# Decoder layer on one core: new orders of the steps on four engines

## The diff under test

The lists of TensorE, VectorE, ScalarE and GpSimd are replaced by other orders of the same steps, and the steps on TensorE take other PSUM banks. The waits follow from the lists. One wait is other than before: the first vk waits for the step zv, which fills vkey, instead of for the step zero, which fills nat. The list of the stores is as it was.

```diff
 C_LEN = C_HEAD + D
 
 PE_ORDER = """
-rb.0.0@0 xt.0.0@1 qkv.0.0@2 qkv.0.1@3 wc.0.0@4 xt.1.0@5 cdft.0.0@6 qkv.1.0@7 qkv.1.1@1 cproj.0.0@0 xt.2.0@2 xt.3.0@4
-cdft.1.0@5 vtr.0.0@6 score.0.0@3,0,2,4 qkv.2.0@7 qkv.2.1@5 cproj.1.0@1 score.1.0@6,3,0,2 flip.0.0@4 flip.0.1@1 qkv.3.0@7
-flip.0.2@4 qkv.3.1@5 flip.0.3@1 vtr.1.0@6 cdft.2.0@4 pv.0.0@3 flip.1.0@1 score.2.0@6,0,2,7 cproj.2.0@4 vt2.0.0@3 flip.1.1@1
-vtr.2.0@5 wo.0.0@6 flip.1.2@3 cdft.3.0@1 flip.1.3@0 score.3.0@6,5,3,2 pv.1.0@7 dft.0.0@0 flip.2.0@1 flip.2.1@4 qp.0.0@7
-vt2.1.0@0 flip.2.2@6 vtr.3.0@1 flip.2.3@5 corr.0.0@7,3 flip.3.0@1 cproj.3.0@2 flip.3.1@4 flip.3.2@0 pv.2.0@6 wo.1.0@3
-flip.3.3@7 pv.3.0@5 ov.0.0@1 vt2.2.0@4 y2.0.0@0 dft.1.0@2 vt2.3.0@3 wo.2.0@7 qp.1.0@6 wo.3.0@1 xt3.0.0@5 corr.1.0@4,0
-gate.0.0@2 up.0.0@3 up.0.1@7 up.0.2@6 up.0.3@1 up.0.4@5 up.0.5@2 up.0.6@3 up.0.7@0 down.0.0@4 down.0.1@7 down.0.2@6 ov.1.0@1
-dft.2.0@5 dft.3.0@2 y2.1.0@4 down.0.3@3 qp.2.0@7 qp.3.0@6 down.0.4@0 xt3.1.0@1 corr.2.0@5,2 gate.1.0@4 corr.3.0@3,7 up.1.0@1
-up.1.1@6 up.1.2@0 up.1.3@4 up.1.4@2 up.1.5@5 up.1.6@1 up.1.7@6 down.0.5@0 down.0.6@3 down.0.7@7 down.1.0@4 down.1.1@0
...
-down.2.4@6 gate.3.0@2 up.3.0@0 up.3.1@4 up.3.2@1 up.3.3@3 up.3.4@7 up.3.5@5 up.3.6@6 up.3.7@2 down.2.5@0 down.2.6@4
-down.2.7@1 down.3.0@0 down.3.1@3 down.3.2@4 down.3.3@1 down.3.4@7 down.3.5@0 down.3.6@5 down.3.7@3
+rb.0.0@0 xt.0.0@1 xt.1.0@2 qkv.0.0@1 xt.2.0@2 wc.0.0@0 qkv.0.1@3 qkv.1.0@4 cdft.0.0@5 xt.3.0@3 qkv.1.1@2 score.0.0@0,5,1,6
+vtr.0.0@4 cdft.1.0@7 qkv.2.0@0 cproj.0.0@1 qkv.2.1@4 flip.0.0@6 score.1.0@1,5,2,3 flip.0.1@0 flip.0.2@7 flip.0.3@4
+cproj.1.0@1 pv.0.0@4 qkv.3.0@2 vtr.1.0@3 qkv.3.1@5 flip.1.0@4 vt2.0.0@3 flip.1.1@1 wo.0.0@3 score.2.0@4,5,2,7 vtr.2.0@0
+cdft.2.0@6 flip.1.2@4 cdft.3.0@0 dft.0.0@3 flip.1.3@5 vtr.3.0@2 qp.0.0@3 pv.1.0@5 corr.0.0@3,6 flip.2.0@7 flip.2.1@5
+score.3.0@0,2,4,1 vt2.1.0@3 flip.2.2@6 flip.2.3@7 wo.1.0@3 cproj.2.0@5 pv.2.0@7 ov.0.0@4 cproj.3.0@5 y2.0.0@4 vt2.2.0@7
+dft.1.0@2 flip.3.0@1 flip.3.1@3 qp.1.0@2 wo.2.0@7 flip.3.2@1 xt3.0.0@4 flip.3.3@6 corr.1.0@3,2 gate.0.0@4 up.0.0@7 up.0.1@4
+up.0.2@1 up.0.3@6 up.0.4@2 dft.2.0@3 up.0.5@0 pv.3.0@4 ov.1.0@3 qp.2.0@6 down.0.0@1 down.0.1@5 vt2.3.0@3 up.0.6@4 y2.1.0@7
+wo.3.0@6 down.0.2@1 corr.2.0@7,5 down.0.3@4 xt3.1.0@6 up.0.7@0 down.0.4@2 dft.3.0@5 down.0.5@1 gate.1.0@6 qp.3.0@0 up.1.0@5
+up.1.1@7 up.1.2@4 ov.2.0@3 corr.3.0@6,2 y2.2.0@3 up.1.3@7 down.0.6@4 down.0.7@0 down.1.0@5 up.1.4@1 xt3.2.0@7 up.1.5@2
...
+up.2.7@7 up.3.0@5 down.2.3@3 up.3.1@2 up.3.2@6 down.2.4@7 down.2.5@0 down.2.6@5 down.2.7@7 up.3.3@2 up.3.4@6 down.3.0@0
+down.3.1@6 down.3.2@7 up.3.5@0 down.3.3@2 up.3.6@5 down.3.4@0 up.3.7@5 down.3.5@2 down.3.6@7 down.3.7@5
 """
 
 DVE_ORDER = """
-st1.0.0 st1.1.0 st1.2.0 nat.0.0 st1.3.0 ft.0.0 nat.0.1 ft.0.1 nat.1.0 nat.1.1 ft.1.0 ft.1.1 smax.0.0 smax.0.1 smax.0.2
-smax.0.3 nat.2.0 nat.2.1 ft.2.0 smax.1.0 ft.2.1 smax.1.1 nat.3.0 pvt.0.0 nat.3.1 val.0.0 smax.1.2 smax.1.3 ft.3.0 x1.0.0
-ft.3.1 st2.0.0 smax.2.0 smax.2.1 smax.2.2 smax.2.3 pvt.1.0 val.1.0 smax.3.0 prod.0.0 smax.3.1 smax.3.2 top.0.0 smax.3.3
-hit.0.0 w8.0.0 x1.1.0 pvt.2.0 st2.1.0 val.2.0 pvt.3.0 val.3.0 x2.0.0 st3.0.0 x1.2.0 prod.1.0 x1.3.0 st2.2.0 st2.3.0 top.1.0
-ga.0.0 hit.1.0 w8.1.0 gg.0.0 mac.0.0 mac.0.1 mac.0.2 x2.1.0 st3.1.0 mac.0.3 prod.2.0 prod.3.0 mac.0.4 top.2.0 ga.1.0 hit.2.0
-top.3.0 gg.1.0 w8.2.0 hit.3.0 w8.3.0 mac.0.5 mac.0.6 mac.0.7 mac.1.0 mac.1.1 mac.1.2 mac.1.3 x2.2.0 st3.2.0 mac.1.4 mac.1.5
...
+st1.0.0 st1.1.0 st1.2.0 st1.3.0 nat.0.0 ft.0.0 nat.0.1 ft.0.1 nat.1.0 nat.1.1 ft.1.0 smax.0.0 smax.0.1 ft.1.1 smax.0.2
+smax.0.3 nat.2.0 nat.2.1 ft.2.0 ft.2.1 smax.1.0 pvt.0.0 smax.1.1 val.0.0 nat.3.0 nat.3.1 smax.1.2 x1.0.0 smax.1.3 st2.0.0
+ft.3.0 ft.3.1 smax.2.0 smax.2.1 smax.2.2 prod.0.0 smax.2.3 pvt.1.0 top.0.0 val.1.0 hit.0.0 w8.0.0 x1.1.0 smax.3.0 st2.1.0
+smax.3.1 pvt.2.0 val.2.0 smax.3.2 x2.0.0 smax.3.3 st3.0.0 prod.1.0 x1.2.0 st2.2.0 top.1.0 hit.1.0 w8.1.0 ga.0.0 pvt.3.0
+val.3.0 gg.0.0 prod.2.0 mac.0.0 mac.0.1 x2.1.0 st3.1.0 x1.3.0 st2.3.0 top.2.0 mac.0.2 hit.2.0 w8.2.0 mac.0.3 prod.3.0
+mac.0.4 ga.1.0 x2.2.0 mac.0.5 st3.2.0 top.3.0 gg.1.0 mac.0.6 mac.0.7 mac.1.0 hit.3.0 w8.3.0 mac.1.1 mac.1.2 mac.1.3 x2.3.0
...
+mac.2.7 mac.3.0 mac.3.1 mac.3.2 mac.3.3 mac.3.4 mac.3.5 mac.3.6 mac.3.7
 """
 
 ACT_ORDER = """
-xc.0.0 xte.0.0 rbe.0.0 xc.1.0 xc.2.0 wce.0.0 xte.1.0 xc.3.0 cde.0.0 whi.0.0 cpe.0.0 xte.2.0 xte.3.0 cde.1.0 vk.0.0 whi.0.1
-sev.0.0 sev.0.1 sev.0.2 sev.0.3 whi.0.2 cpe.1.0 whi.0.3 exp.0.0 exp.0.1 sev.1.0 exp.0.2 sev.1.1 exp.0.3 vk.1.0 sev.1.2
...
+xc.0.0 xc.1.0 xte.0.0 rbe.0.0 xte.1.0 xc.2.0 xte.2.0 xc.3.0 whi.0.0 cde.0.0 wce.0.0 xte.3.0 whi.0.1 sev.0.0 sev.0.1 sev.0.2
+vk.0.0 sev.0.3 cpe.0.0 cde.1.0 whi.0.2 whi.0.3 exp.0.0 sev.1.0 exp.0.1 exp.0.2 exp.0.3 sev.1.1 sev.1.2 sev.1.3 vk.1.0
...
+sq.3.1 rel.3.3 rel.3.4 sq.3.2 sq.3.3 rel.3.5 sq.3.4 rel.3.6 sq.3.5 sq.3.6 rel.3.7 sq.3.7
 """
 
 POOL_ORDER = """
-zero.0.0 zv.0.0 rs1.0.0 rs1.1.0 rs1.2.0 xb.0.0 rs1.3.0 wlo.0.0 wlo.0.1 psub.0.0 psub.0.1 psub.0.2 psub.0.3 wlo.0.2 psub.1.0
...
+rs1.0.0 zero.0.0 rs1.1.0 rs1.2.0 zv.0.0 xb.0.0 rs1.3.0 wlo.0.0 psub.0.0 psub.0.1 psub.0.2 psub.0.3 wlo.0.1 psub.1.0 psub.1.1
+psub.1.2 rs2.0.0 psub.1.3 psub.2.0 psub.2.1 psub.2.2 wlo.0.2 psub.2.3 wlo.0.3 mix.0.0 rs2.1.0 psub.3.0 psub.3.1 psub.3.2
+psub.3.3 rs3.0.0 xlo.0.0 rs2.2.0 mix.1.0 gs.0.0 rs2.3.0 xlo.1.0 rs3.1.0 mix.2.0 gs.1.0 xlo.2.0 mix.3.0 rs3.2.0 gs.2.0
...
@@ -403,7 +403,7 @@
                 if name == "vk":
                     act.wait_ge(full["vtr"], NTH[("vtr", a, 0)])
                     if a == 0:
-                        act.wait_ge(done["zero"], 1)
+                        act.wait_ge(done["zv"], 1)
                     if a >= 2:
                         act.wait_ge(full["pv"], NTH[("pv", a - 2, 0)])
                     for half in range(2):
```

More of the change, by code:

```diff
@@ L59 @@
-down.1.2@3 ov.2.0@7 ov.3.0@2 down.1.3@4 y2.2.0@5 down.1.4@0 down.1.5@1 down.1.6@3 xt3.2.0@7 y2.3.0@6 down.1.7@4 gate.2.0@5
-up.2.0@2 up.2.1@0 up.2.2@1 up.2.3@3 up.2.4@7 up.2.5@6 up.2.6@4 up.2.7@5 down.2.0@2 down.2.1@0 down.2.2@1 xt3.3.0@3 down.2.3@7
-down.2.4@6 gate.3.0@2 up.3.0@0 up.3.1@4 up.3.2@1 up.3.3@3 up.3.4@7 up.3.5@5 up.3.6@6 up.3.7@2 down.2.5@0 down.2.6@4
-down.2.7@1 down.3.0@0 down.3.1@3 down.3.2@4 down.3.3@1 down.3.4@7 down.3.5@0 down.3.6@5 down.3.7@3
+rb.0.0@0 xt.0.0@1 xt.1.0@2 qkv.0.0@1 xt.2.0@2 wc.0.0@0 qkv.0.1@3 qkv.1.0@4 cdft.0.0@5 xt.3.0@3 qkv.1.1@2 score.0.0@0,5,1,6
@@ new lines @@
+up.0.2@1 up.0.3@6 up.0.4@2 dft.2.0@3 up.0.5@0 pv.3.0@4 ov.1.0@3 qp.2.0@6 down.0.0@1 down.0.1@5 vt2.3.0@3 up.0.6@4 y2.1.0@7
+wo.3.0@6 down.0.2@1 corr.2.0@7,5 down.0.3@4 xt3.1.0@6 up.0.7@0 down.0.4@2 dft.3.0@5 down.0.5@1 gate.1.0@6 qp.3.0@0 up.1.0@5
+up.1.1@7 up.1.2@4 ov.2.0@3 corr.3.0@6,2 y2.2.0@3 up.1.3@7 down.0.6@4 down.0.7@0 down.1.0@5 up.1.4@1 xt3.2.0@7 up.1.5@2
+down.1.1@1 up.1.6@4 down.1.2@5 gate.2.0@2 up.1.7@4 down.1.3@0 up.2.0@1 ov.3.0@5 down.1.4@4 up.2.1@2 down.1.5@0 y2.3.0@1
+down.1.6@5 up.2.2@7 down.1.7@2 up.2.3@6 up.2.4@3 xt3.3.0@7 down.2.0@6 up.2.5@5 down.2.1@2 up.2.6@3 down.2.2@6 gate.3.0@5
@@ L69 @@
-hit.0.0 w8.0.0 x1.1.0 pvt.2.0 st2.1.0 val.2.0 pvt.3.0 val.3.0 x2.0.0 st3.0.0 x1.2.0 prod.1.0 x1.3.0 st2.2.0 st2.3.0 top.1.0
-ga.0.0 hit.1.0 w8.1.0 gg.0.0 mac.0.0 mac.0.1 mac.0.2 x2.1.0 st3.1.0 mac.0.3 prod.2.0 prod.3.0 mac.0.4 top.2.0 ga.1.0 hit.2.0
-top.3.0 gg.1.0 w8.2.0 hit.3.0 w8.3.0 mac.0.5 mac.0.6 mac.0.7 mac.1.0 mac.1.1 mac.1.2 mac.1.3 x2.2.0 st3.2.0 mac.1.4 mac.1.5
-mac.1.6 x2.3.0 st3.3.0 mac.1.7 ga.2.0 gg.2.0 mac.2.0 mac.2.1 mac.2.2 mac.2.3 mac.2.4 ga.3.0 gg.3.0 mac.2.5 mac.2.6 mac.2.7
@@ L73 @@
-mac.3.0 mac.3.1 mac.3.2 mac.3.3 mac.3.4 mac.3.5 mac.3.6 mac.3.7
+st1.0.0 st1.1.0 st1.2.0 st1.3.0 nat.0.0 ft.0.0 nat.0.1 ft.0.1 nat.1.0 nat.1.1 ft.1.0 smax.0.0 smax.0.1 ft.1.1 smax.0.2
+smax.0.3 nat.2.0 nat.2.1 ft.2.0 ft.2.1 smax.1.0 pvt.0.0 smax.1.1 val.0.0 nat.3.0 nat.3.1 smax.1.2 x1.0.0 smax.1.3 st2.0.0
+ft.3.0 ft.3.1 smax.2.0 smax.2.1 smax.2.2 prod.0.0 smax.2.3 pvt.1.0 top.0.0 val.1.0 hit.0.0 w8.0.0 x1.1.0 smax.3.0 st2.1.0
+smax.3.1 pvt.2.0 val.2.0 smax.3.2 x2.0.0 smax.3.3 st3.0.0 prod.1.0 x1.2.0 st2.2.0 top.1.0 hit.1.0 w8.1.0 ga.0.0 pvt.3.0
@@ L74 @@
+val.3.0 gg.0.0 prod.2.0 mac.0.0 mac.0.1 x2.1.0 st3.1.0 x1.3.0 st2.3.0 top.2.0 mac.0.2 hit.2.0 w8.2.0 mac.0.3 prod.3.0
+mac.0.4 ga.1.0 x2.2.0 mac.0.5 st3.2.0 top.3.0 gg.1.0 mac.0.6 mac.0.7 mac.1.0 hit.3.0 w8.3.0 mac.1.1 mac.1.2 mac.1.3 x2.3.0
+mac.1.4 ga.2.0 st3.3.0 gg.2.0 mac.1.5 mac.1.6 mac.1.7 mac.2.0 ga.3.0 mac.2.1 mac.2.2 mac.2.3 mac.2.4 mac.2.5 gg.3.0 mac.2.6
+mac.2.7 mac.3.0 mac.3.1 mac.3.2 mac.3.3 mac.3.4 mac.3.5 mac.3.6 mac.3.7
 """
 ACT_ORDER = """
-xc.0.0 xte.0.0 rbe.0.0 xc.1.0 xc.2.0 wce.0.0 xte.1.0 xc.3.0 cde.0.0 whi.0.0 cpe.0.0 xte.2.0 xte.3.0 cde.1.0 vk.0.0 whi.0.1
@@ new lines @@
+vk.0.0 sev.0.3 cpe.0.0 cde.1.0 whi.0.2 whi.0.3 exp.0.0 sev.1.0 exp.0.1 exp.0.2 exp.0.3 sev.1.1 sev.1.2 sev.1.3 vk.1.0
+cpe.1.0 vte.0.0 exp.1.0 exp.1.1 sev.2.0 vk.2.0 xs.0.0 sev.2.1 sev.2.2 dfe.0.0 exp.1.2 exp.1.3 sev.2.3 cde.2.0 vk.3.0 cde.3.0
```

(15 more changed lines are left out.)

## The program it belongs to

```python
def attn(x, Wqkv, bqkv, Wo, bo):                 # 16 heads of 8
    qkv = (x @ Wqkv.T + bqkv).reshape(B, H, S, 3 * hd)
    q, k, v = jnp.split(qkv, 3, axis=-1)
    scores = jnp.einsum('bhsd,bhtd->bhst', q, k) / math.sqrt(hd)
    vals = jnp.einsum('bhst,bhtd->bhsd', jax.nn.softmax(scores, axis=-1), v)
    return vals.reshape(B, S, D) @ Wo.T + bo

def xattn(queries, keys, values, wq, wk, wv, wo):
    Q, K, V = ...                                # projections, as (B, H, Dh, L)
    corr = irfft(rfft(Q) * conj(rfft(K)), n=Lv)
    top_vals, top_idx = jax.lax.top_k(corr, 4)
    w = jax.nn.softmax(top_vals, axis=-1)
    for i in range(4):
        out = out + w[..., i, None] * take_along_axis(V, (t - top_idx[..., i]) % Dh, axis=2)
    return out.transpose(0, 2, 1, 3).reshape(Bv, Lv, D) @ wo

def moe(xf, gate_w, w_up, w_down, expert_bias):  # 8 experts, hidden 256
    scores = jax.nn.sigmoid(xf @ gate_w.T)
    _, sel = jax.lax.top_k(scores + expert_bias, 2)
    for e in range(8):
        w_t = sum(where(sel == e, scores at sel, 0))
        out += square(relu((xf * w_t[:, None]) @ w_up[e].T)) @ w_down[e].T

x = x + attn(layernorm(x), ...)
x = x + xattn(layernorm(x), ctx, ctx, ...)
x = x + moe(layernorm(x), ...)
```

## Where the time went without the edit

| what | value |
|---|---|
| time, three runs | 124.0, 125.15, 125.38 us; median 125.15 us |
| profiled execution, span | 122.6 us |
| TensorE busy | 108.5 us, 88% |
| TensorE busy, 60 to 110 us | 50.0 us of 50 |
| VectorE busy | 85.7 us, 70% |
| ScalarE busy | 80.7 us, 66% |
| GpSimd busy | 50.1 us, 41% |
| chain that ended last, TensorE's share | 75%; down (L839) 24%, up (L828) 19% |
| granted TensorE clock | full in all slices |

### One profiled run, no edit

How to read it: one execution, slowest core, us unless ns; L and a number is a source line. 1 busy time by engine, 2 the same in 40 slices (tenths; PEclk the granted TensorE clock), 3 DMA queues, 4 the chain that set the end, 5 groups by cost and what they waited for, 6 DMA issues and landing times.

```text
span 122.6 us, 4137 instructions
## 1 busy us (share of the span) xinstructions
PE 108.5 (88%) x1580; PEld 97.9 (80%) x1580; DVE 85.7 (70%) x328; ACT 80.7 (66%) x191; POOL 50.1 (41%) x81
## 2 busy tenths in 40 slices
PE   0469999996984989788999999999999999999990
PEld 0126787785973977567999989999999999999990
DVE  0427999899492999999974499988487236506761
ACT  0374699792792797266799774249966969708940
POOL 8868519993349374444850042054036002100000
PEclk9999999999999999999999999999999999999999
DMA  3999600000000000000000000001001000000101
GB/s 89 263 360 368 269 11 5 0 5 11 0 5 0 5 0 8 0 5 0 0 0 8 0 0 3 5 0 43 0 3 48 0 0 0 5 0 0 43 0 43
DMA packets 4868, 4.92 MB, mean 40 GB/s; under 512 B 497, under 2 KB 4337, under 8 KB 4722
## 3 DMA queue, kind: packets, MB, share of 16 engines
q1 hardware_dynamic: 3568, 3.74, 8.8%
q10 hardware_dynamic: 1282, 0.94, 2.9%
HBM read 4.15 MB, written 0.52 MB: 38 GB/s over the span
## 4 chain that ended last, share of the span: by engine, by line
PE 75%; DVE 6%; issue 6%; ACT 5%; ACTq 3%; POOL 2%; DVEq 0%
PE ps L839 24%; PE ps L828 19%; PE ps L692 6%; PE ps L721 5%; PE ps L788 3%; PE ps L731 2%; PE ps L769 2%; PE ps L747 2%; PE ps L817 1%; PE ps L797 1%; ACT praw L396 1%; PE ps L711 1%; POOL mixT L317 1%; PE ps L777 1%; PE ps L702 1%
## 5 line engine op out<-in xcount | busy, mean ns | idle before, releaser
L651 DVE SCALAR_TENSOR_TENSOR x<-ps,w,x 128x128 f32<-128x128 f32 x64 | 19.2, 344 | 16.5 <-PE ps L839 16.5
L839 PE MATMUL ps<-wdn_sb,hid 128*128 128x128 f32 x256 | 30.6, 276 | 0.0
L839 PEld LDWEIGHTS ps<-wdn_sb,hid 128*128 128x128 f32 x256 | 29.5, 192 | 0.3 <-ACT hid L475 0.2
L475 ACT ACTIVATE hid<-rel 128x512 f32<-128x512 f32 x32 | 19.7, 630 | 10.0 <-PE ps L839 9.8
L469 ACT ACTIVATE rel<-ps 128x512 f32<-128x512 f32 x32 | 18.2, 592 | 2.6 <-PE ps L828 1.7
L310 POOL TENSOR_TENSOR praw<-praw,negm 128x512 f32<-128x512 f32 x16 | 16.4, 1044 | 6.4 <-DVE negm L539 6.3
L828 PE MATMUL ps<-xhi,whi 128*128 128x256 f32 x64 | 18.4, 288 | 0.0
L828 PE MATMUL ps<-xhi,wlo 128*128 128x256 f32 x64 | 18.0, 281 | 0.0
L828 PE MATMUL ps<-xlo,whi 128*128 128x256 f32 x64 | 18.0, 281 | 0.0
L828 PEld LDWEIGHTS ps<-xhi,whi 128*128 128x128 f32 x64 | 12.0, 188 | 0.1
L828 PEld LDWEIGHTS ps<-xlo,whi 128*128 128x128 f32 x64 | 12.1, 188 | 0.0
(11 more groups left out here) (104 smaller groups left out, 196.9 us busy)
## 6 DMA issues: line engine op xcount, KB each, us to landing
wup_sb<-w_up SPq DMA_DIRECT2D x2, 512.0 KB, 8.3
wdn_sb<-w_down SPq DMA_DIRECT2D x1, 1024.0 KB, 10.1
c_sb<-ctxt SPq DMA_DIRECT2D x4, 128.0 KB, 5.2
out<-x SPq DMA_DIRECT2D x4, 128.0 KB, 1.8
x_sb<-x SPq DMA_DIRECT2D x3, 128.0 KB, 4.7
con<-consts ACTq DMA_DIRECT2D x1, 264.0 KB, 5.6
wmid_sb<-w_mid ACTq DMA_DIRECT2D x2, 128.0 KB, 4.7
wa_sb<-w_cen SPq DMA_DIRECT2D x1, 192.0 KB, 3.2
```

Of the source, the lines that this page charges most:

```text
L475: nc.scalar.activation(hid[:, u % 3, :], rel[:, u % 3, :], ACT.Square).then_inc(done["sq"], 1)
L651: nc.vector.scalar_tensor_tensor(x12[:, 2 * a + t, :], psum("down", a, e)[:, D * t:D * (t + 1)], w2[:, a, t, e:e + 1], x12[:, 2 * a + t, : ...
L839: last = mm(y_ps[:, D * t:D * (t + 1)], hid[:, u % 3, 2 * P * half + P * t:2 * P * half + P * (t + 1)], wdn_sb[:, e, half, :], start=(half ...
```

## On the chip

New time over old: 0.968, so faster.

| what | before | after |
|---|---|---|
| time, median of four runs | 125.12 us | 121.02 us (120.8 to 121.19) |
| ratio, 95% interval | | 0.968 (0.9623 to 0.9736) |
| span of the profiled execution | 122.6 us | 119.0 us |
| TensorE busy | 108.5 us | 108.9 us |
| TensorE idle, 20 to 60 us | 5.5 us | 2.0 us |

A forecast was written before the change was run, and what follows sets the result against it. It took TensorE to set the pace, nearly full from 60 us but idle for 5.5 us between 20 and 60 us; recovering half, some 2.7 us, with the tail unchanged, gave 122.5 us, range 119.0 to 126.0 us.

The forecast's parts named there:

- the place and the sum: TensorE idle from 20 to 60 us, 5.5 us in all: half, some 2.7 us, was expected to go, giving 122.5 us.
- The new start: VectorE takes the fourth st1 ahead of nat.0.0: 0.47 us and the aggregation behind it leave the first feat tiles' way.
- the reason for the idle time: TensorE before the first expert matmuls at 58.69 us: said to lack ready work, as in 1.80 us at 37.13 us.
- chunk 0 earlier and expert steps filling gaps: TensorE: chunk 0's product and up.0 come earlier; up and down steps fill gaps while chunks 2 and 3 are in attention.
- chunk 0's lead: Chunk 0's correlation product, at 42.20 us before, was expected 3 to 4 us earlier, and up.0 with it.
- The rival that did not come: Late chunks' ov, y2, xt3, corr between expert steps: a dozen 0.4 us holds, 4.8 us, about 127 us; slower 0.17.

## Review

### Why the prediction was right on the time and wrong on a step

**Main cause.** In the kernel before, TensorE ran out of instructions twice: for 1.04 us in the middle of the scores of chunk 2 and for 1.80 us in the middle of the attention product (pv) of chunk 1. In the new kernel both stops are gone, and they are 2.84 of the 3.6 us between the spans (122.6 and 119.0 us). That such stops set the time is shown by the new kernel with 101 small instructions ahead of its first step, run while TensorE had nothing to do, and its order untouched: the ends of the instruction blocks move, three stops of 4.02 us in all appear, and it takes 126.45 us, no faster than the kernel before (125.26 us on the same chip). With 257 such instructions, about one whole block, the stops vanish again and it takes 121.54 us.

**The rows behind it.** Instructions come in packets of 16 KB, and all stops lie a multiple of 256 instructions apart, within one. Both stops of the kernel before end 2.71 and 2.74 us after their packet began; the ten stops in the kernels with extra instructions end 2.33 to 2.87 us after one. In the old order the attention product of chunk 0 and the scores of chunk 2 stood nearly side by side, as did the scores of chunk 3 and the attention product of chunk 1, and a score step burns 256 instructions in 1.59 us: TensorE was through the block ahead of each stop in 2.5 and 1.9 us. In the new kernel the same two blocks hold slower steps and last 6.1 and 3.4 us, and the packets behind them began 5.1 and 2.4 us before use. That is the order at this one alignment: the same order with 101 instructions ahead stops for 4.02 us, so the order as such is not free of stops. Nobody had planned where the blocks end; that the stops vanished was luck. The Trainium skill says under "Runtime: NRT & Kernel Launch", in "Instruction fetch mechanics", that instruction memory is refilled in 16 KiB blocks of 256 instructions, and that crossing a boundary is "mostly hidden". The block size agrees with these traces; the second holds in the new kernel, and not at two boundaries of the old one, which cost 2.84 us.

**Right: the place and the sum.** The prediction took half of TensorE's 5.5 us of idle time between 20 and 60 us, some 2.7 us, and 122.5 us as the time. The idle time fell by 3.5 us, to 2.0 us, and the time to 121.02 us, inside the range of 119.0 to 126.0. That the sum came out so near was in part luck: the half was taken without a row behind it, and 2.84 of the 3.5 us were stops that the prediction did not know. The new start, from which it expected some of the gain, gave little: the first score step begins at 14.84 instead of 16.17 us, but the second at 20.30 instead of 20.06 us.

**Wrong: the reason for the idle time.** The prediction read the 1.80 us in the pv step of chunk 1 as TensorE running out of work that was ready. All its operands were there: 19 of its 64 matmuls had run, and such a step waits only ahead of its first. The trace said so with "issue" as what ended the pause, and that was passed over. So the way in which the gain was to come, chunk 0 earlier and expert steps filling gaps, is at most a part of it: the idle time from 20 to 60 us that is not a stop fell by only 0.68 us.

**Mis-sized: chunk 0's lead.** The prediction had the product in chunk 0's correlation, and with it the first up, 3 to 4 us earlier; the product came 6.2 us earlier (42.20 to 35.98 us) and the first up 5.8 us. Both stops lay ahead of it, and chunk 0's transform no longer stands behind a score step and a pv step. The lead is not the gain: 5.8 us at the first up became 3.6 us at the end, since 2.1 us of chunk 3's steps moved behind it.

**The rival that did not come.** The prediction's way to a slower kernel was that late steps, set singly between expert steps, hold TensorE by 0.4 us each. From 60 to 110 us TensorE is busy for 49.97 of 50 us in the new kernel.

**Open.** What the order is worth without the stops is not measured. By the idle times an estimate is some 0.8 us (3.6 - 2.84). By another it is next to nothing: with 4.02 us of stops the new order took 1.2 us more than the old one with 2.84 us (126.45 and 125.26 us), which is what the stops alone would make (the 4.02 us are those of one execution, of 128.26 us). The old kernel with its dense steps moved apart lost its stops and still took 127.06 to 130.88 us, as TensorE then waited 1.8 and 1.6 us for ScalarE's copies; the new kernel with chunk 0 held back took 130.1 us, as VectorE's list tied chunk 1 to it. Neither isolates the order. Shifting the old kernel by 129 instructions gave 4.22 us of stops and a time too scattered (125.78 to 130.23 us) to price them. Nor is it shown what sets the start of a packet: in the old kernel it came 0.8 and 0.9 us after TensorE entered the block ahead, at the 2.14 us stop of the new order with 101 instructions 3.1 us after (22.66 and 19.53 us), so the speed at which a block is used up is not the whole account.

### What to carry to other kernels

An idle time of TensorE in the middle of a step that waits only ahead of its first matmul, ended by "issue", is no wait for another engine: look whether an instruction packet began 2.3 to 2.9 us before its end, and count whether such stops lie a multiple of 256 instructions apart. Steps of many tiny fp32 matmuls (6.2 ns an instruction here) are best not put back to back; slow steps between them can give the next block time to come, if the other engines' lists are moved along. A few extra instructions ahead of such a stretch can change the time by microseconds (4.9 us between 101 and 257 of them): compare two orders at more than one alignment before crediting the order.

### What was not expected of the hardware

A wait instruction of TensorE that is already true cost about 0.11 us each in a row (144 of them put the first step at 16.42 us, 256 at 28.75 us), while 257 instructions of tiny matmuls and their weight loads, put ahead of the first step, were done by 2.92 us.

The granted clock, full in all slices of the kernels before and after, fell to 1.2 GHz for stretches in several runs after TensorE had stood still: with chunk 0 held back, behind waits of 1.04 and 2.42 us, the mean from 40 to 50 us was 0.75, and the 128 matmuls of a score step took 2.22 instead of 1.60 us. The two lines, as in the windows and the timeline of that kernel:

```profile
40.00:50.00 10.00, 5.67 (x152) 5.11 (x153) 5.35 (x26) 2.00 (x8) 2.27 (x2) 0.75 0.01 2
```

```profile
42.89 2.22 PE L721 MATMUL ps<-feat 32*64 32x64 f32 x128
```

So a pause can cost more than its own length. It need not: in the old kernel with its dense steps moved apart, TensorE waited 1.6 and 1.8 us between 33 and 41 us, and the clock stayed full, as in this line of its windows:

```profile
30.00:40.00 10.00, 6.38 (x281) 5.59 (x280) 6.83 (x15) 5.24 (x15) 6.14 (x8) 1.00 0.01 3
```
